# Four score matmuls, not two, between the groups of the VO product, in an attention kernel on eight cores

**Profiler page.** How to read it: one execution, slowest core, us unless ns; L and a number is a source line. 1 busy time by engine, 2 the same in 40 slices (tenths; PEclk the granted TensorE clock), 3 DMA queues, 4 the chain that set the end, 5 groups by cost and what they waited for, 6 DMA issues and landing times.

```text
span 7246.5 us, 62840 instructions; the slowest of 8 cores (7227.5 to 7246.5 us)
## 1 busy us (share of the span) xinstructions
PE 6253.1 (86%) x26244; PEld 2495.8 (34%) x26244; DVE 1179.3 (16%) x1570; ACT 1165.0 (16%) x1306; POOL 72.9 (1%) x95
## 2 busy tenths in 40 slices
PE   0699999999999999996899999999999999994445
PEld 0233343333333333332333333333333333331111
DVE  0111111111111111111211111111111111113222
ACT  0111111111111111111111111111111111111111
POOL 0000000000000000000000000000000000000000
PEclk9999999999999999997999999999999999996555
DMA  9211102111211110113111121111111121113000
GB/s 203 75 24 24 20 16 41 24 24 24 41 24 24 24 33 14 24 24 70 58 24 24 24 53 24 24 24 38 39 17 19 24 47 24 24 24 87 35 35 23
DMA packets 155136, 260.95 MB, mean 36 GB/s; under 512 B 35568, under 2 KB 65264, under 8 KB 153584
## 3 DMA queue, kind: packets, MB, share of 16 engines
q0 software_dynamic: 78704, 156.26, 12.9%
q1 hardware_dynamic: 35520, 67.11, 3.0%
q10 hardware_dynamic: 40640, 33.56, 1.7%
HBM read 354.44 MB, written 41.94 MB: 55 GB/s over the span
## 4 chain that ended last, share of the span: by engine, by line
PE 82%; ACT 7%; DMA 4%; DVE 3%; issue 3%; ACTq 0%; POOL 0%; DVEq 0%; SPq 0%; POOLq 0%
PE ps_a L358 24%; PE ps_b L358 24%; PE ps_vo L389 13%; PE ps_a L332 8%; ACT E L321 6%; PE ps_sc L300 5%; PE ps_q L722 2%; PE ps_h L707 2%; PE ps_sc L243 2%; ACT Hc L713 1%; DMA fmc<-xts 1%; DMA arow<-ats 1%; PE ps_vo L276 1%; DMA x_tok<-x 1%; DVE pT L365 1%
## 5 line engine op out<-in xcount | busy, mean ns | idle before, releaser
L321 ACT ACTIVATE E<-ps_sc 128x1024 bf16<-128x1024 f32 x1024 | 1018.8, 1023 | 5056.8 <-PE ps_sc L300 5051.0
L358 PE MATMUL ps_a<-E,x_tok 128*128 128x512 bf16 x8192 | 1809.9, 379 | 0.0
L358 PE MATMUL ps_b<-E,x_tok 128*128 128x512 bf16 x8192 | 1809.9, 379 | 0.0
L358 PEld LDWEIGHTS ps_a<-E,x_tok 128*128 128x128 bf16 x8192 | 801.6, 98 | 966.5
L358 PEld LDWEIGHTS ps_b<-E,x_tok 128*128 128x128 bf16 x8192 | 801.5, 98 | 966.6
L389 PE MATMUL ps_vo<-vo_sb,pT 128*128 128x512 bf16 x4096 | 969.5, 380 | 73.3 <-DVE pT L365 67.7
L300 PE MATMUL ps_sc<-xq,xk_g 64*128 64x512 bf16 x2048 | 689.7, 427 | 152.6 <-ACT E L321 146.8
L332 PE MATMUL ps_a<-E,onesb 128*128 128x512 bf16 x2048 | 581.9, 454 | 87.7 <-ACT E L321 87.7
L389 PEld LDWEIGHTS ps_vo<-vo_sb,pT 128*128 128x128 bf16 x4096 | 360.2, 97 | 653.5 <-issue 287.1
L407 DVE TENSOR_TENSOR att<-ps_vo,att 128x512 f32<-128x512 f32 x480 | 331.9, 691 | 839.8 <-PE ps_vo L389 839.8
L365 DVE TENSOR_TENSOR pT<-ps_a,shr 128x512 bf16<-128x512 f32 x256 | 177.1, 692 | 1585.2 <-PE ps_a L358 1585.2
(11 more groups left out here) (68 smaller groups left out, 656.9 us busy)
## 6 DMA issues: line engine op xcount, KB each, us to landing
vo_sb<-vo POOLq DMA_DIRECT2D x64, 2048.0 KB, 15.5
fmc<-xfs SPq DMA_DIRECT2D x24, 1024.0 KB, 7.3
ats<-att SPq DMA_DIRECT2D x8, 2048.0 KB, 12.8
x_tok<-x POOLq DMA_DIRECT2D x8, 1024.0 KB, 30.0
xts<-x_tok ACTq DMA_DIRECT2D x4, 2048.0 KB, 25.7
xfs<-fmc ACTq DMA_DIRECT2D x8, 1024.0 KB, 5.4
att<-ats SPq DMA_DIRECT2D x4, 2048.0 KB, 15.9
xa<-x SPq DMA_DIRECT2D x4, 2048.0 KB, 12.7
```

The costliest lines, as they stand in the source:

```text
L321: e.activation(o, i, ACT.Exp), inc="s_expgrp")
L358: e.matmul(o, l, r, start=st, stop=sp), inc=inc)
```

**Starting point.**

| what | value |
| --- | --- |
| time before, median of 2 runs | 7917.28 us (7591.5 to 8243.06) |
| the profiled execution: its own time | 7248.04 us |
| the profiled execution: span of the slowest core | 7246.5 us |
| spans of the 8 cores | 7227.5 to 7246.5 us |
| mean granted TensorE clock of the cores | 0.906 to 0.908 |
| TensorE busy | 6253.1 us (86%) |
| VectorE busy | 1179.3 us (16%) |
| ScalarE busy | 1165.0 us (16%), of it the exponentials 1018.8 us |
| the sums with ones (L332), 2048 matmuls | 581.9 us |
| scores (L300), 2048 matmuls | 689.7 us |
| VO product (L389), 4096 matmuls | 969.5 us |

**Reference program.**

```python
def reference(x, Q, K, VO, U1, V1, b1, U2, V2, b2):   # x [4, 4096, 1024]
    # attention, 16 heads: Q, K [16, 64, 1024], VO [16, 1024, 1024]
    xq = einsum('btd,hrd->bthr', x, Q)
    xk = einsum('bud,hrd->buhr', x, K)
    scores = einsum('bthr,buhr->bthu', xq, xk) / 32
    attn = softmax(scores, axis=3)
    x = layernorm(x + einsum('bthu,bud,hde->bte', attn, x, VO))
    # low-rank FFN: U1 [1024, 256], V1 [256, 4096], U2 [4096, 256], V2 [256, 1024]
    H = gelu((x @ U1) @ V1 + b1)
    return layernorm(x + (H @ U2) @ V2 + b2)
```

**Patch.** After each VO group, four score matmuls of the next step are issued in place of two. The eight groups then carry all 32 of them, and the loop after the last group finds none left. No instruction is added or removed.

```diff
             for tt in range(NTT):
                 for eh in range(2):
                     emit_vo_group(tt, eh)
                     if sc is not None:
-                        next(sc, None)
-                        next(sc, None)
+                        for _ in range(4):
+                            next(sc, None)
             if sc is not None:
                 for _ in sc:
                     pass
```

**Outcome.** Change in run time: -5.1%.

With four score matmuls after each VO group the kernel is faster: the ratio to before is 0.949, with a 95% interval of 0.942 to 0.957. The median over 12 runs is 7360.02 us (6914.78 to 7865.06), that of before over 10 runs 7775.05 us (7249.42 to 8285.72). Four runs of after took 6914.78 to 6918.35 us; the two of before behind the ratio took 7249.42 and 7319.67 us. Against 7249.42 alone the change gives 6915 / 7249 = 0.954, 334 us less.

What follows compares the result with a forecast made beforehand. TensorE was taken to bound the attention steps, except behind each VO product, where score matmuls wait for exponentials. 62 steps x 5.8 us (4.0 plus the clock's share) gave 360 us, 4.9% off 7917: 7530 us, range 6850 to 7800.

Steps and rivals of the forecast that it cites:

- The steps: Behind each VO product: a VO group with four score matmuls takes 2.79 us; ScalarE, needing 1.9 us, keeps up.
- The saving ahead of the sums: Behind each VO product: the sums start near 3089.9 in place of 3093.91, 4.0 us saved a step.
- The hole left before the sums: TensorE's idle time between the last scores and the sums: shrinks to some 2 us.
- the prediction said half: In the 9.4 us tail behind the VO product of before: half of TensorE's time is unused.
- The clock: In the 32 sums: the granted clock stays up, 8.46 us becomes 6.9, another 1.6 to 2 us a step.
- The sum: Over 62 steps: 5.8 us each, 360 us, 4.9% of 7248 us; 248 us, 3.4%, if the clock drop stays.
- the level: Timed runs of before (7591 to 8243 us) lie above the profiled execution, so the level is less sure than the ratio.
- The way to the other side: All cores: denser TensorE work draws 8 us more half clock per step, costing 4 us; with drop kept, near 7920 us.

**Why the prediction was right, and where a term was off.**

The main cause: before, 16 of the 32 score matmuls of the next step stood behind the VO product, where each pair waits for ScalarE; the seven exponentials in a row took 6.68 us. With four scores after each VO group they run under the VO matmuls. The time from the first VO matmul to the first sum fell from 28.54 to 24.31 us, in 62 steps 262 us. That it is the exponentials is shown by shortening them from 1.02 to 0.38 us (a quarter of the columns): the order of before then took 24.6 us and that of after 23.2, so the change was worth 1.4 us in place of 4.2.

- The steps: a VO group with four scores was put at 2.79 us and took 2.79; ScalarE was said to keep up, and its two exponentials took 1.94 us of each group.
- The saving ahead of the sums was put at 4.0 us a step, worked out from one step; it was 4.23 on average. In 37 of the 62 steps of before this stretch was longer (28.6 to 29.0 us) than in the one it was read from (28.29), and in all of these the clock fell earlier: 21.1 to 23.4 us after the first VO matmul, against 24.3 in the step that was read. So a part of the saving ahead of the sums is clock as well.
- The hole left before the sums was put at some 2 us and was 1.85.
- In before, TensorE was idle for 3.8 of the 9.4 us behind the VO product, 40%, where the prediction said half; no term was worked out from this.
- The clock is the step that was mis-sized. The prediction said that the clock would stay up and give 1.6 to 2 us a step. Its 1.6 compared 8.46 us, which counts to the end of the last sum, with 6.9, which counts starts; like with like (7.07) it is 1.4 in that step. Over all steps there were 2.0 us to gain, 8.75 against 6.7. The sums gained 8.75 - 7.69 = 1.06 us, since in 38 of the 64 a part still ran at half clock, where before it was so in all. With 8 needless matmuls put into the idle 1.85 us before the sums, the last 43 of the 64 sums took 6.7 us (the granted clock of the whole stretch before them was 0.82); with the four scores put ahead of each VO group, so that the last group fills that time, 62 of 64 did. So the idle 1.85 us was what kept the drop alive.
- The sum: 4.23 + 1.06 = 5.3 us where 5.8 were said, 62 x 5.3 = 329 us in place of 360 (5.0% of 7248, said as 4.9%). The best runs went from 7249 to 6915 us, a ratio of 0.954, where 0.951 was forecast. The measured ratio, 0.949 (0.942 to 0.957), is nearer only because one of its two runs of before took 7319.67 us. The agreement is in part luck: a tail term too small by 0.2 us and a clock term too large by some 0.7 us a step, which partly cancel, and an interval wider than the error.
- The median, 7360 us, lies below the 7530 forecast because the level moved: the 7917 us of before were the median of only two runs, and ten runs gave 7775 us. The ratio carried, the level did not.
- The way to the other side, denser work that draws more half clock, did not show: between the two cores compared here the mean granted clock rose from 0.907 to 0.936.

The Trainium skill's page "TensorE: Matmul & The Clock Gate" tells, in the section "A second HAM failure mode: psum-queue depth-cycling", of a kernel whose TensorE idles briefly and often between groups of matmuls, so that the clock swings between its two levels. This case agrees with the picture: in the tail of before, with 0.33 us of waiting ahead of each pair of score matmuls, the granted clock fell from 1.00 to 0.50 in all 62 steps with scores.

What stays open is what of that tail makes the clock fall. With exponentials cut to a quarter and two scores a group, 18 score matmuls came in a row, with brief waits, then 0.73 us of idle time, and the clock fell to half in all 62 steps with scores, in 30 of them before that idle time. With four scores a group, the same 0.73 us and no such run of scores, it fell to half in none of them. So the fall does not need the idle time just before the sums, and 0.73 us of it alone is not enough. Whether it is the brief waits or the score matmuls themselves, which use 64 of the 128 rows, was not tried. Nor was it tried to take the load of the next VO weights out of the tail: with the four scores and the filler it lay beside sums at full clock, so the load alone does not do it.

**What to carry to other kernels.**

When two engines pass tiles back and forth through a few buffers, spread the producer's work over all of the other work there is, at no more per piece than the buffers hold and the consumer clears: here four tiles, two exponentials (1.94 us) under 2.79 us of TensorE. Place the pieces ahead of the covering work, not behind it, so that the last piece is covered as well. With the four scores ahead of each VO group the kernel took another 221 us less (6915 to 6694), in three parts: the idle time before the sums was covered, the first four scores filled the wait for pT, and the clock stayed up in the sums. And when you count what the clock gives back, look at the idle time that is left: 1.85 us of it before the sums still had the clock at half in a part of 38 of the 64 sums.

**What was unexpected of the hardware.**

- Eight matmuls a step without use made the kernel shorter by 51 us (6915 to 6864), since the 32 matmuls behind them ran at full clock: 6.7 us in place of up to 8.4.
- In after, the idle time before the sums is the same (1.85 us) in 60 of the 64 steps, and still the sums change between 6.7 us, in 26 steps, and mostly 8.2 to 8.4 us, in 38.
- The fall of the clock did not follow the idle time alone. With exponentials cut to a quarter, 0.73 us of it stood before the sums in both orders: with two scores a group the clock fell to half in all 62 steps with scores, with four in none.
- In before, the clock fell 3.7 to 7.9 us before the sums, while TensorE was still computing scores, and an early fall went with a long stretch from the first VO matmul to the first sum: 28.2 to 28.5 us with a fall 24.2 to 24.5 us after that matmul, 29.0 with one at 21.1 to 21.5.
